# Graph network kernel on one core: bias in the square root, another split of the casts, weights in PSUM, and the index checks at the end of the prologue

## The chip, the cores and the metric

The kernel runs on 1 core of a Trainium2 chip (trn2). Its engines work side by side, each through its own queue in order: TensorE (PE, with its weight loads shown apart as PEld), VectorE (DVE), ScalarE (ACT), GpSimd (POOL, here only issuing gathers) and SyncE (SP, issuing DMAs). They wait for each other through semaphores. The metric is device time in microseconds (us) of one execution; lower is better. Three runs of the kernel before gave 2130.35, 2138.08 and 2155.67 us, median 2138.08.

## What is computed

A pre-norm residual block of two graph layers over 6250 nodes of 128 features and 106250 edges sorted by destination. Edges are drawn at random and come in both directions, with one loop for each node.

```python
h = jnp.maximum(_layernorm(x, axis=-1), 0.0)
x = x + _L0_gnn_ref(h, edge_index, edge_weight, edge_attr_128, W_msg, W_self)
#   msg = edge_weight * (h_i[dst] + h_j[src] + edge_attr @ W_e); agg = segment_sum(msg, dst)
#   returns agg + h @ W_self
h = jnp.maximum(_layernorm(x, axis=-1), 0.0)
x = x + _L1_gnn_ref(h, edge_index, W1_l, b1_l, W1_r, W2_l, b2_l, W2_r)
#   two mean-aggregating convolutions: mean @ W_l.T + b_l + x @ W_r.T, a relu between, log_softmax behind
# _layernorm: m = mean(x); v = var(x); return (x - m) / jnp.sqrt(v + eps), eps = 1e-5
```

## The kernel before, in words

Nodes are padded to 49 blocks of 128. Everything that is added up by destination is a matmul against a 0/1 (or weighted) matrix that DVE builds from indices.

**Prologue** (`common_*`, L354 to L474). DVE counts where the edge windows of each node begin, then runs ten **check** instructions (L381 to L390) on the index table: whether edges are sorted, whether a node has too many edges for the fast path, and so on. It sums them into `vt`; PE adds `vt` over the partitions (L453), and DVE copies the result into `flag` (L422). Then come seven chunks of the layer norm of x: DVE makes mean and variance (`stats`), ACT the square root and the scaling (`root`, `apply`), DVE the reciprocal with one refinement (`scale`). After the third chunk DVE reads gathered destination rows (L426 to L431) and gives POOL the positions for 13 further gathers. Each engine then reads `flag` and branches (`choose`, L468): a slow general path if a check failed, else the fast path (`direct`). DVE's first work in the fast path is `slots` (L721) and `windows` (L739 to L751), SP's is `cnt_out` (L756, L758), then the edge rows for the first groups (L825).

**Sum and count stage**, about 110 to 1375 us. The fast path is a list of tasks. A planner written in Python gives each a tick, with small offsets (`LAG`, `LAG2`), sorts by tick, and each engine runs its own tasks in that order. Groups of 1536 edges are gathered by POOL (`load_group`, L852) and summed by PE (`level1`, L877). Meanwhile `hot` makes matrices of ones and zeros on DVE in bf16: `Rt` (L1198), `Jt` (L1209), and, for the nodes of the last 13 blocks, three weighted products (L1206): ew in three bf16 parts `wp`, times `Rt`. PE multiplies them (`count`, L1231 to L1235), and ACT empties the counts (L1247) into `Cb` (uint8, stored to `c_d`) or `Mt`. In one block after another `block_sum`, `block_flip`, `block_mix` and `block_norm` make the layer-0 result and its norm. `block_mix` on DVE ends with the variance (L1055) and `shifted` (L1061: ve = variance + eps), ACT takes the square root of `ve` (L1071); `block_norm` on DVE has the reciprocal rs, a refinement rs·(1.5 − 0.5·ve·rs²) in three instructions (L1087, L1092, L1096), and the bias (L1100), then ACT's relu (L1106).

**Dense stage**, about 1375 us to the end: the two convolutions. The count matrix is read back as uint8 (`load_counts`, `Ut`), in pieces of 7 source blocks for 4 destination blocks (or 2, in one chunk of ten). Each piece is cast to fp32r in two units (`cast`): the first holds 4 of the 7 source blocks (2048 elements in each partition), the second 3 (1536 elements). There are 280 units. `unit_by` (L1316) says which engine casts which: of every five units ACT has the second and the fourth, DVE the rest. `Kt` has 4 slots (NK), so unit t may be cast once `dense` has used unit t − 4. `dense` (L1419) multiplies 8 (or 6) times per unit, hi and lo part of the features. The last 11 blocks are done by gathers instead (`gather`, L1458; `gather1`, L1493; `gather_sum`, L1538). `take` (L1435), `apply_w` (L1614, L1626), `give` (L1129, L1137) and `give_r` (L1149, L1156) finish each block of a layer; the second layer adds the softmax (L1632, L1651, L1665, L1684).

PSUM has `pc` (four banks) and `ps[0]` to `ps[3]`. In `ps[3]` columns 0 to 97 hold the row 0..195 in bf16 that `hot` compares with; layer 1 of `give_r` uses columns 256 to 383 of the same bank, in the dense stage.

## Time and profile before

| | |
|---|---|
| median of three runs | 2138.08 us (2130.35 to 2155.67) |
| profiled execution | 2137.86 us, of which the span is 2135.9 us |
| PE busy | 1390.9 us (65%) |
| PE weight loads | 1090.6 us (51%) |
| DVE busy | 1055.1 us (49%), 2116 instructions |
| ACT busy | 720.3 us (34%), 1202 instructions |
| POOL busy | 1042.0 us (49%) |
| mean granted TensorE clock | 0.82 of full speed |

Times in the rows are from the start of the span. Busy times of a group are in us, the mean of one instruction in ns; behind the next bar is how long the engine sat idle just before these instructions, and behind each arrow who ended that. "issue" means that nothing was seen to be waited for, "remote" that the releaser is unknown.

### The profile page before, as it was taken

Reading aid. Unit: us, or ns where it says so; the run is one execution under the profiler, and the core shown is the slowest. Engines: PE = TensorE matmul, PEld = TensorE weight load, DVE = VectorE, ACT = ScalarE, POOL = GpSimd, SP = SyncE. Lnnn points to the kernel's source line nnn. Section 1 sums busy time; section 2 is a strip of 40 time slices with the busy share of each in tenths; the row PEclk is TensorE's granted clock in tenths of the full one; section 3 lists DMA queues with packets and bytes.
Section 4 is the critical chain, followed back from the end, with each engine's and each line's share of the span. In section 5 each row is a group of like instructions: output and inputs, shape, how many; then the busy total and the mean of one; then the engine's idle time right before and its main releaser. Section 6 shows DMA issues by size and latency. Waiting matters only on the chain. (4 is left out here: it accounts for less than half of the span.)

```text
span 2135.9 us, 27420 instructions
## 1 busy us (share of the span) xinstructions
PE 1390.9 (65%) x9615; PEld 1090.6 (51%) x9615; DVE 1055.1 (49%) x2116; ACT 720.3 (34%) x1202; POOL 1042.0 (49%) x1044
## 2 busy tenths in 40 slices
PE   0246665565656666765666554568886896888887
PEld 0134554454545554554555433356665675666666
DVE  6544445445345545544445454334443354555556
ACT  4122323333233333333233444323332333343334
POOL 4755244444444444444435446247665514666660
PEclk9966778777778888887778767679998897988889
DMA  7335233333333334343323334545554555555544
GB/s 226 96 94 167 80 92 100 109 117 104 94 100 114 102 117 118 102 119 97 93 90 110 119 120 139 148 115 165 158 155 116 142 157 148 161 144 163 154 136 117
DMA packets 320510, 266.99 MB, mean 125 GB/s; under 512 B 32329, under 2 KB 297956, under 8 KB 320372
## 3 DMA queue, kind: packets, MB, share of 16 engines
q1 hardware_dynamic: 272708, 189.44, 30.0%
q0 software_dynamic: 33552, 69.34, 11.9%
q10 hardware_dynamic: 14112, 6.43, 1.0%
q8 instruction: 80, 1.31, 0.3%
q14 instruction: 58, 0.48, 0.1%
HBM read 212.08 MB, written 53.00 MB: 124 GB/s over the span
## 5 line engine op out<-in xcount | busy, mean ns | idle before, releaser
L852 POOL DMA_INDIRECT Dt<-h_d,idx x624 | 610.5, 978 | 699.9 <-PE ps L877 510.1
L1458 POOL DMA_INDIRECT Dg<-g_d,idx x390 | 405.2, 1039 | 318.0 <-issue 109.1
L1419 PE MATMUL pc<-Kt,hi 128*128 128x512 f32 (+1 forms) x980 | 415.7, 427 | 20.0 <-issue 12.6
L1419 PE MATMUL pc<-Kt,lo 128*128 128x512 f32 (+1 forms) x980 | 397.5, 409 | 5.0 <-issue 4.8
L1247 ACT ACTIVATE Cb<-pc 128x784 uint8<-128x784 f32 x304 | 244.5, 823 | 286.9 <-remote 168.3
L1235 PE MATMUL pc<-Jt,Rt 128*128 128x196 bf16 x1216 | 176.2, 281 | 224.3 <-ACT Cb L1247 156.2
L1352 DVE CAST Kt<-Ut 128x2048 fp32r<-128x2048 uint8 (+3 forms) x168 | 234.6, 1403 | 71.1 <-PE pc L1419 43.5
L1235 PEld LDWEIGHTS pc<-Jt,Rt 128*128 128x128 bf16 x1216 | 114.2, 109 | 278.3 <-issue 231.7
L1419 PEld LDWEIGHTS pc<-Kt,hi 128*128 128x128 f32 x980 | 202.3, 206 | 68.5 <-issue 23.2
L1419 PEld LDWEIGHTS pc<-Kt,lo 128*128 128x128 f32 x980 | 201.4, 205 | 44.0 <-issue 8.0
L1209 DVE TENSOR_TENSOR Jt<-ps,keyT 128x1568 bf16<-128x1568 bf16 x204 | 196.8, 970 | 48.9 <-remote 33.0
L1354 ACT ACTIVATE Kt<-Ut 128x1536 fp32r<-128x1536 uint8 (+3 forms) x112 | 181.5, 1622 | 77.1 <-PE pc L1419 43.1
L1275 PE MATMUL ps<-Mt,H 128*128 128x128 f32 x1274 | 183.5, 304 | 14.3 <-issue 14.1
L1275 PEld LDWEIGHTS ps<-Mt,H 128*128 128x128 f32 x1274 | 174.2, 218 | 19.4 <-issue 18.7
L1247 ACT ACTIVATE Mt<-pc 128x784 f32<-128x784 f32 x104 | 84.8, 823 | 241.6 <-PE pc L1233 124.6
L1206 DVE TENSOR_TENSOR RW<-Rt,wp 128x1024 bf16<-128x1024 bf16 x104 | 67.3, 689 | 162.0 <-PE pc L1233 91.6
L1231 PE MATMUL pc<-Jt,Rt 128*128 128x196 bf16 x416 | 112.9, 271 | 51.3 <-ACT Mt L1247 25.3
L1198 DVE TENSOR_TENSOR Rt<-ps,remT 128x2048 bf16<-128x2048 bf16 x102 | 124.2, 1217 | 33.4 <-remote 20.0
L877 PE MATMUL ps<-Dt,Sw 128*32 128x257 f32 x1248 | 100.8, 464 | 54.5 <-ACT Pt L887 18.4
L1156 DVE TENSOR_TENSOR rt<-ps,bia 128x128 f32<-128x128 f32 x98 | 28.4, 290 | 185.3 <-remote 110.5
L1232 PE MATMUL pc<-Jt,RW 128*128 128x196 bf16 x416 | 112.4, 270 | 9.8 <-issue 9.8
L1233 PE MATMUL pc<-Jt,RW 128*128 128x196 bf16 x416 | 112.7, 271 | 6.5 <-issue 6.4
(155 smaller groups left out, 1641.9 us busy)
## 6 DMA issues: line engine op xcount, KB each, us to landing
Ut<-c_d SPq DMA_DIRECT2D x126, 448.0 KB
Dt<-in_ea SPq DMA_DIRECT2D x208, 192.0 KB
c_d<-Cb SPq DMA_DIRECT2D x38, 784.0 KB
Dq<-in_ea SPq DMA_DIRECT2D x77, 192.0 KB
Dt<-h_d,idx POOLq DMA_INDIRECT x624
g_d<-ht ACTq DMA_DIRECT2D x98, 64.0 KB
r_d<-rt SPq DMA_DIRECT2D x98, 64.0 KB
sp<-g_d SPq DMA_DIRECT2D x14, 448.0 KB
```

Of the source, the lines that this page charges most:

```text
L852: e.indirect_dma_start(Dt[:, s, t, 0:128], None, h_d, bass.IndirectOffsetOnAxis(idx[:, c:c + 1], 0))\
L1198: link(e, e.tensor_tensor(pairs(R), every(ip[:, 0:128], 16), each(remT[:, 8 * k:8 * k + 16, :], 64), ALU.is_equal))
L1209: e.tensor_tensor(pairs(Jt[:, i % NJ, :, :]), every(ip, 8), each(keyT[:, 8 * k:8 * k + 8, :], 98), ALU.is_equal).then_inc(s_jr, 1)
L1231: e.matmul(dst, own, J, start=True, stop=False)
L1233: last = e.matmul(dst, RW[:, m % 2, 1, w, :], J, start=False, stop=True)
L1235: last = e.matmul(dst, own, J, start=True, stop=True)
L1247: e.activation(dst.rearrange("p q (w d) -> p w q d", d=4), src.rearrange("p w (q d) -> p w q d", d=4), ACT.Copy).then_inc(s_ce, 1)
L1275: last = e.matmul(ps[2][:, 0:128], H[:, q, :], Mt[:, q, :], start=(q == 0), stop=(q == NB - 1))
L1352: e.tensor_copy(dst, src).then_inc(s_kv, 1)
L1354: e.activation(dst, src, ACT.Copy).then_inc(s_ka, 1)
L1419: last = e.matmul(pc[:, k % 2, 0:n], part[:, q, :], Kt[:, t % NK, j - q0, 0:n], start=(x == 0 and t % 2 == 0 and j == 0 and part is hi), s ...
L1458: e.indirect_dma_start(Dg[:, s, t, :], None, (g1_d, g2_d)[L], bass.IndirectOffsetOnAxis(idx[:, c:c + 1], 0)).then_inc(s_gg[s], 16)
```

## The change

Four edits.

1. **eps as a bias.** A tile `epst` holds eps. `block_mix` drops `shifted`: the variance itself releases ACT, whose square root takes eps as its bias operand. `block_norm` keeps three refinement instructions, with eps added inside the first.
2. **Casts.** `unit_by` alternates, so ACT casts each first unit (4 of the 7 source blocks) and DVE each second unit (3 of 7).
3. **Weights in PSUM.** Once in four `hot` steps DVE copies the three parts of the weights for those steps into `ps[3]` (96 fp32 columns), and the three products read them there. `give_r` of layer 1 moves from `ps[3]` to `ps[2]`.
4. **Checks last.** The ten check instructions, PE's sum and the flag copy now stand behind the last chunk of the layer norm.

```diff
@@ prologue, DVE
+            e.memset(epst[:, :], EPS).then_inc(s_ep, 1)
             e.tensor_tensor(wv[:, 13:26], cnt[:, :], con[:, CC2:CC2 + NWC], ALU.is_gt)
-            e.scalar_tensor_tensor(wv[:, 26:29], chk[:, KL:KL + 3], -31.0, chk[:, KF:KF + 3], ALU.add, ALU.is_gt)
...
-            e.tensor_reduce(vt[:, :], wv[:, 0:33], AX.X, ALU.add).then_inc(s_v, 1)
+            def checks():
+                e.scalar_tensor_tensor(wv[:, 26:29], chk[:, KL:KL + 3], -31.0, chk[:, KF:KF + 3], ALU.add, ALU.is_gt)
...
+                e.tensor_reduce(vt[:, :], wv[:, 0:33], AX.X, ALU.add).then_inc(s_v, 1)
@@
                 if c + 1 < 7:
                     stats(c + 1)
-                if c == 1:
-                    e.wait_ge(s_vp, 1)
-                    e.tensor_copy(flag[0:1, 0:1], ps[2][0:1, 0:1]).then_inc(s_flag, 1)
                 scale(c)
...
+            checks()
+            e.wait_ge(s_vp, 1)
+            e.tensor_copy(flag[0:1, 0:1], ps[2][0:1, 0:1]).then_inc(s_flag, 1)
@@ block_mix
             def variance(e):
                 e.wait_ge(s_t2, n + 1)
-                e.bn_aggr(mv[:, i, 0, :], st[:, i, 0, :]).then_inc(s_t3, 1)
-
-            def shifted(e):
-                e.wait_ge(s_t3, n + 1)
                 if n >= 2:
                     e.wait_ge(s_q2, n - 1)
-                e.tensor_scalar(ve[:, i, 0:1], mv[:, i, 0, 1:2], EPS, None, ALU.add).then_inc(s_x1, 1)
+                e.bn_aggr(mv[:, i, 0, :], st[:, i, 0, :]).then_inc(s_x1, 1)
@@ act
-                e.activation(sd[:, i, 0:1], ve[:, i, 0:1], ACT.Sqrt).then_inc(s_q2, 1)
+                if n == 0:
+                    e.wait_ge(s_ep, 1)
+                e.activation(sd[:, i, 0:1], mv[:, i, 0, 1:2], ACT.Sqrt, bias=epst[:, 0:1]).then_inc(s_q2, 1)
@@ block_norm: three instructions for three
-                e.scalar_tensor_tensor(tm[:, i, 0:1], rs[:, i, 0:1], ve[:, i, 0:1], rs[:, i, 0:1], ALU.mult,
-                                       ALU.mult).then_inc(s_t5, 1)
+                e.tensor_scalar(tm[:, i, 0:1], mv[:, i, 0, 1:2], EPS, rs[:, i, 0:1], ALU.add, ALU.mult)\
+                    .then_inc(s_t5, 1)
...
-                e.tensor_scalar(tm[:, i, 0:1], tm[:, i, 0:1], -0.5, 1.5, ALU.mult, ALU.add).then_inc(s_t6, 1)
+                e.tensor_scalar(tm[:, i, 0:1], tm[:, i, 0:1], rs[:, i, 0:1], -0.5, ALU.mult, ALU.mult)\
+                    .then_inc(s_t6, 1)
...
-                e.tensor_tensor(rs[:, i, 0:1], rs[:, i, 0:1], tm[:, i, 0:1], ALU.mult).then_inc(s_t7, 1)
+                e.scalar_tensor_tensor(rs[:, i, 0:1], tm[:, i, 0:1], 1.5, rs[:, i, 0:1], ALU.add, ALU.mult)\
+                    .then_inc(s_t7, 1)
@@ give_r
-            o = (0, 3)[L]
+            o = (0, 2)[L]
@@ hot
+                    if m % 4 == 0:
+                        pair = wp[:, :, 8 * m:8 * m + 32, :].rearrange("p a w two -> p a (w two)").bitcast(F32)
+                        link(e, e.tensor_copy(ps[3][:, 256:352].rearrange("p (a w) -> p a w", w=32), pair))
                     for part, to in ((1, RW[:, m % 2, 0, :, :]), (2, RW[:, m % 2, 1, :, :]), (0, own)):
-                        e.tensor_tensor(pairs(to), pairs(own), each(wp[:, part, 8 * m:8 * m + 8, :], 64), ALU.mult)
+                        e.tensor_tensor(pairs(to), pairs(own), each(wpp[:, part, 8 * (m % 4):8 * (m % 4) + 8, :], 64), ALU.mult)
@@ who casts
-        unit_by = ["act" if t % 5 in (1, 3) else "dve" for t in range(4 * NI)]
+        unit_by = [("act", "dve")[t % 2] for t in range(4 * NI)]
```

The order on DVE at the end of the prologue. Before, the last chunk's `scale` stands last ahead of the branch:

```order
L408 TENSOR_TENSOR tm<-tm,ve 128x7
L409 TENSOR_SCALAR tm<-tm 128x7
L412 TENSOR_TENSOR rs<-rs,tm 128x7
L413 SCALAR_TENSOR_TENSOR nm<-mv,rs 128x7
L470 TENSOR_LOAD flag
```

and in the changed kernel the checks (`ck`, `wv`, `vt`) and the flag stand between:

```order
L419 SCALAR_TENSOR_TENSOR nm<-mv,rs 128x7
L387 SCALAR_TENSOR_TENSOR wv<-chk 128x3
L388 TENSOR_TENSOR wv<-chk,con 128x1
L389 TENSOR_TENSOR wv<-chk,con 128x1
L390 TENSOR_TENSOR ck<-chk 128x831
L391 TENSOR_REDUCE wv<-ck 128x1
L392 TENSOR_SCALAR ck<-chk 128x831
L393 TENSOR_SCALAR ck<-chk 128x831
L394 TENSOR_TENSOR ck<-ck 128x831
L395 TENSOR_REDUCE wv<-ck 128x1
L396 TENSOR_REDUCE vt<-wv 128x1
L437 CAST flag<-ps 1x1
```

So nothing but the flag moved past the norm; it goes out after the last chunk and no longer during the second.

The order on DVE where the dense stage goes from its first layer to its second (`Kt` casts, `ut` of `apply_w`, `rt` of `give_r`, `aT` of `take`). Before:

```order
L1352 CAST Kt<-Ut 128x1536
L1626 SCALAR_TENSOR_TENSOR ut<-pc,invc,rl 128x128
L1352 CAST Kt<-Ut 128x1536
L1156 TENSOR_TENSOR rt<-ps,bia 128x128
L1352 CAST Kt<-Ut 128x1536
L1352 CAST Kt<-Ut 128x2048 x2
L1435 COPY aT<-pc 128x512
```

In the changed kernel:

```order
L1361 CAST Kt<-Ut 128x1536
L1635 SCALAR_TENSOR_TENSOR ut<-pc,invc,rl 128x128
L1361 CAST Kt<-Ut 128x1536
L1162 TENSOR_TENSOR rt<-ps,bia 128x128
L1361 CAST Kt<-Ut 128x1536 x2
L1444 COPY aT<-pc 128x512
```

Two casts of 2048 elements left this piece of DVE's queue and one of 1536 came in. On ACT at the same place (`hi` is the high part of the features). Before:

```order
L1354 ACTIVATE Kt<-Ut 128x2048
L1389 ACTIVATE hi<-sp 128x896 x2
L1354 ACTIVATE Kt<-Ut 128x1536
L1389 ACTIVATE hi<-sp 128x896
L1354 ACTIVATE Kt<-Ut 128x1536
```

In the changed kernel:

```order
L1363 ACTIVATE Kt<-Ut 128x2048
L1398 ACTIVATE hi<-sp 128x896
L1363 ACTIVATE Kt<-Ut 128x2048
L1398 ACTIVATE hi<-sp 128x896
L1363 ACTIVATE Kt<-Ut 128x2048
```

ACT's casts are all of the larger form, and stand closer together.

## Rows read from the trace of the kernel before

**Rows 1.** Windows: length; busy us (instructions) of PE, PEld, DVE, ACT, POOL; clock; DMA

```profile
113.00:1128.00 1015.00, 632.93 (x5308) 517.06 (x5298) 506.45 (x1049) 326.07 (x572) 447.57 (x461) 0.78 0.36 107
1375.00:2136.00 761.00, 609.57 (x3262) 472.76 (x3254) 370.24 (x623) 268.81 (x403) 405.24 (x390) 0.89 0.51 144
```

**Rows 2.** Timeline of DVE in the prologue: start us, us, instruction, idle before

```profile
7.58 0.16 DVE L381 SCALAR_TENSOR_TENSOR wv<-chk 128x3 f32<-128x3 int32 x1
...
13.01 0.19 DVE L390 TENSOR_REDUCE vt<-wv 128x1 f32<-128x33 f32 x1
...
29.09 1.88 DVE L426 TENSOR_TENSOR rcm<-rows,con 128x1664 f32<-128x1664 int32 x1
...
49.30 0.17 DVE L413 SCALAR_TENSOR_TENSOR nm<-mv,rs 128x7 f32<-128x7 f32 x1 [1.04 <-DVE rs L412]
54.45 1.02 DVE L721 TENSOR_TENSOR drel<-dix 128x831 f32<-128x831 int32 x1 [4.99 <-issue]
```

**Rows 3.** Timeline of SP, PE and ACT behind the prologue

```profile
84.78 29.14 SPq L825 DMA_DIRECT2D Dt<-in_ea  x16
...
90.76 2.80 PE L877 MATMUL ps<-Dt,Sw 128*32 128x257 f32 x24 [7.38 <-DVE Sw L833]
...
111.39 0.39 ACT L887 ACTIVATE Pt<-ps 128x257 f32<-128x257 f32 x1 [29.20 <-remote]
```

**Rows 4.** Groups by form, the casts: count, busy us, mean ns, idle before

```profile
L1352 DVE CAST Kt<-Ut 128x1536 fp32r<-128x1536 uint8 x74 | 129.1, 1746 | 20.2 <-PE pc L1419 13.9 <-remote 4.5 <-issue 1.9
...
L1354 ACT ACTIVATE Kt<-Ut 128x2048 fp32r<-128x2048 uint8 x50 | 95.3, 1907 | 33.7 <-PE pc L1419 24.0 <-issue 6.5 <-DMA Ut<-c_d 3.2
L1352 DVE CAST Kt<-Ut 128x2048 fp32r<-128x2048 uint8 x76 | 93.6, 1232 | 47.5 <-PE pc L1419 26.3 <-remote 18.2 <-issue 2.6
L1354 ACT ACTIVATE Kt<-Ut 128x1536 fp32r<-128x1536 uint8 x52 | 76.5, 1476 | 33.9 <-remote 21.1 <-PE pc L1419 11.7 <-issue 1.1
```

**Rows 5.** Chain that ended last: two units of the dense product

```profile
1994.89 1.87 PE pc L1419 x8
1996.98 1.40 PE pc L1419 x6
```

**Rows 6.** Waits of PE from 1375 us on: us in total, times, longest

```profile
PE pc L1419 <- issue: 17.3, 19, 5.9
...
PE pc L1419 <- DVE Kt L1352: 3.7, 1, 3.7
...
PE pc L1419 <- ACT Kt L1354: 2.9, 2, 2.3
```

**Rows 7.** Groups by form, the bf16 products, the block chain and a copy into PSUM

```profile
L1209 DVE TENSOR_TENSOR Jt<-ps,keyT 128x1568 bf16<-128x1568 bf16 x204 | 196.8, 970 | 48.9 <-remote 33.0 <-PE pc L1235 13.3
...
L1206 DVE TENSOR_TENSOR RW<-Rt,wp 128x1024 bf16<-128x1024 bf16 x104 | 67.3, 689 | 162.0 <-PE pc L1233 91.6 <-remote 69.8
...
L1106 ACT ACTIVATE ht<-x,nm,rs 128x128 f32<-128x128 f32 x49 | 23.9, 487 | 6.7 <-DVE nm L1100 6.7
L1646 ACT ACTIVATE ht<-ut 128x128 f32<-128x128 f32 x49 | 15.1, 308 | 58.3 <-issue 30.9 <-DVE ut L1626 27.3
...
L1061 DVE TENSOR_SCALAR ve<-mv 128x1 f32<-128x1 f32 x49 | 7.5, 154 | 1.9 <-issue 0.2
...
L727 DVE COPY ps<-i 128x98 f32<-128x98 f32 x1 | 0.3, 264 | 0.0
```

**Rows 8.** Timeline of DVE and POOL side by side, at two places

```profile
715.43 1.28 DVE L1206 TENSOR_TENSOR RW<-Rt,wp 128x1024 bf16<-128x1024 bf16 x2
715.82 2.32 POOL L852 DMA_INDIRECT Dt<-h_d,idx  x1 [0.30 <-issue]
...
1481.25 1.43 DVE L1352 CAST Kt<-Ut 128x2048 fp32r<-128x2048 uint8 x1 [0.57 <-PE pc L1419]
...
1481.93 1.55 POOL L1458 DMA_INDIRECT Dg<-g_d,idx  x1 [0.30 <-issue]
```

**Rows 9.** Groups, POOL's gathers of the dense stage: count, busy us, mean ns, idle before

```profile
L1458 POOL DMA_INDIRECT Dg<-g_d,idx x390 | 405.2, 1039 | 318.0 <-issue 109.1 <-DMA g_d<-ht 100.3 <-PE ps L1493 83.8
```

More of the change, by code:

```diff
@@ L222, in build @@
         ones = sb("ones", [128, 128], F32)
+        epst = sb("epst", [128, 1], F32)
         st = sb("st", [128, 2, 7, 6], F32)
@@ L232, in build @@
         ip = ps[3][:, :].bitcast(BF16)[:, 0:196]
+        wpp = ps[3][:, :].bitcast(BF16)[:, 512:704].rearrange("p (a w two) -> p a w two", w=32, two=2)
         cnt = sb("cnt", [128, NWC], F32)
@@ L330, in build @@
         s_sq = sem("s_sq")
+        s_ep = sem("s_ep")
         s_rs = sem("s_rs")
@@ L380, in common_dve @@
             e.tensor_tensor(wv[:, 13:26], cnt[:, :], con[:, CC2:CC2 + NWC], ALU.is_gt)
[L381 to L390 removed]
+            def checks():
+                e.scalar_tensor_tensor(wv[:, 26:29], chk[:, KL:KL + 3], -31.0, chk[:, KF:KF + 3], ALU.add, ALU.is_gt)
+                e.tensor_tensor(wv[:, 29:30], chk[:, KG:KG + 1], con[:, CLB:CLB + 1], ALU.is_lt)
+                e.tensor_tensor(wv[:, 30:31], chk[:, KH:KH + 1], con[:, CUB:CUB + 1], ALU.is_gt)
+                link(e, e.tensor_tensor(ck1[:, 0:831], chk[:, KA:KA + 831], chk[:, KA + 1:KA + 832], ALU.is_gt))
+                e.tensor_reduce(wv[:, 31:32], ck1[:, 0:831], AX.X, ALU.add)
+                e.tensor_scalar(ck2[:, 0:831], chk[:, KA:KA + 831], 2, None, ALU.arith_shift_right)
+                link(e, e.tensor_scalar(ck3[:, 0:831], chk[:, KB:KB + 831], 2, None, ALU.arith_shift_right))
+                link(e, e.tensor_tensor(ck1[:, 0:831], ck2[:, 0:831], ck3[:, 0:831], ALU.is_equal))
+                link(e, e.tensor_reduce(wv[:, 32:33], ck1[:, 0:831], AX.X, ALU.add))
+                e.tensor_reduce(vt[:, :], wv[:, 0:33], AX.X, ALU.add).then_inc(s_v, 1)
             def stats(c):
@@ L689, in build @@
                              "s_qe", "s_mm")]
-        s_t1, s_t2, s_t3, s_t4, s_t5, s_t6, s_t7 = [sem(f"s_t{i}") for i in range(1, 8)]
+        s_t1, s_t2, s_t4, s_t5, s_t6, s_t7 = [sem(f"s_t{i}") for i in (1, 2, 4, 5, 6, 7)]
         s_h, s_pt, s_pv, s_pr, s_pq = [sem(n) for n in ("s_h", "s_pt", "s_pv", "s_pr", "s_pq")]
@@ L1070, in act @@
                     e.wait_ge(s_r2, n - 1)
-                e.activation(sd[:, i, 0:1], ve[:, i, 0:1], ACT.Sqrt).then_inc(s_q2, 1)
-            task("block_mix", pe=pe, dve=[product, add, moments, variance, shifted], sp=[sp], act=[act])
+                if n == 0:
+                    e.wait_ge(s_ep, 1)
+                e.activation(sd[:, i, 0:1], mv[:, i, 0, 1:2], ACT.Sqrt, bias=epst[:, 0:1]).then_inc(s_q2, 1)
+            task("block_mix", pe=pe, dve=[product, add, moments, variance], sp=[sp], act=[act])
         def block_norm(b):
@@ L1107, in act @@
                     .then_inc(s_h, 1)
-            task("block_norm", dve=[inverse, newton1, newton2, newton3, bias], act=[act])
+            task("block_norm", dve=[inverse, ratio, newton, refined, bias], act=[act])
         turn_of = {}
```

14 lines of the change are left out of this document (3 added, 11 removed).

## The prediction, made before the changed kernel had run

> **What bounds the kernel now.** I read the busy shares of the page first: PE 65%, DVE 49%, POOL 49%, ACT 34%. No engine is full, so the question is whose waits end last. The windows cut the run into stages [rows 1]. In the sum and count stage PE works 633 of 1015 us at a mean granted clock of 0.78, DVE 506, POOL 448, ACT 326. In the dense stage PE works 610 of 761 us at clock 0.89, DVE 370, POOL 405, ACT 269. The chain that ended last then shows the dense stage as one unit of the product after another on PE: 8 matmuls in 1.87 us, 6 in 1.40 [rows 5], so a pair of units takes PE 3.27 us when nothing holds it. The casts that feed these units are not late: PE stood before the dense product 3.7 us for a DVE cast and 2.9 us for an ACT cast in the whole stage, and 17.3 us for nothing that the profile shows [rows 6]. So PE with its queue order and its clock sets the dense stage, and each of the four edits touches an engine that mostly has time. The exception is the prologue, where the engines work one after the other and DVE is the one that all wait for.
>
> **Checks last.** The ten instructions run from 7.58 to 13.20 us (13.01 + 0.19) [rows 2], 5.62 us. They leave there and come back behind the norm, which ended at 49.47 (49.30 + 0.17). DVE's work is the same, but two things are new. First, DVE gets to L426 5.62 us earlier, at 23.5, and needs the 13 gathered rows there. At 29.09 they had landed, since L426 shows no idle; when before that, no row says. So this may take back anything between 0 and 5.62 us; the gathers are issued one by one by POOL up to about the same time, so I take 3.7. Second, the flag needs PE's small sum and comes back; two short instructions like those of 0.17 and 0.19 us in [rows 2], with the hops between them, are some 0.6 us, and were hidden under the norm before. Behind the flag stands the branch: slots began 4.98 us after the norm's end (54.45 − 49.47) and will again. DVE's fast path begins later by 0.6 + 3.7 = 4.3 us, with ends of 0.6 and 6.2. What is queued behind it: the windows, then SP's round trip of the counts, then SP's edge rows at 84.78 and PE's first group at 90.76 [rows 3]; all move by the same. The other four engines took the branch early before and now pay it behind the flag too, but ACT, PE and SP have nothing to do before DVE's tables anyway, and POOL waits for the normed rows to be stored, which come earlier by up to 2 us. There is a hole behind this: PE's first group is done at 93.6 by its rows, and ACT, which only waits for it, moves at 111.39. What holds it for 18 us is not shown. If that is bound to a time and not to PE, the delay vanishes in it. Ends: 0 and +6.2 us; I take **+4**.
>
> **eps as bias.** Out goes L1061, 0.154 us in a chain of 49 blocks [rows 7]: 7.5 us if each were on the path. But ACT's root now reads its bias from a tile. The nearest rows: a relu of 128x128 with scale and bias from tiles takes 487 ns (L1106), the same with none 308 (L1646), so 179 for two operands, 90 ns for one. Net 0.154 − 0.090 = 0.064 us a block, 3.1 us for all; ends −7.5 (operand free) and +1.3 (operand 0.179). The refinement keeps its three instructions. The chain of a block is spread over several ticks and PE goes on with counts meanwhile, so I take a third: **−1**. The Trainium skill ("ScalarE: Activation LUTs", What ACT_TABLE_LOAD costs) says that each [128,1] pointer operand adds about 93 ns to an ACTIVATE, which speaks against calling this edit a pure saving. By that rule the trace agrees with its 90, and the net is 0.061 a block.
>
> **Weights in PSUM.** 13 copies come in. The nearest row is the copy of 98 columns into the same bank, 0.264 us (L727), so 3.4 us, 4 with the wait behind each. They stand ahead of the first product of a block; DVE was idle 162 us before those products, so most of the copies' time is there, but the copy starts behind the wait for PE, not in it. Ends 0 and +4, I take **+1**. The products themselves: 1024 elements in 689 ns from SBUF, and 1568 in 970 with one operand in PSUM (L1209), both about 0.52 ns an element over 150, so reading PSUM changes nothing. What the edit could give is POOL's: a gather beside the products took 2.32 us [rows 8]. But POOL worked 448 of 1015 us in this stage, and its gathers run ahead of PE. I take 0 for that. `give_r` in another bank waits for a reader that is long gone: 0.
>
> **The casts.** 280 units, 140 to each engine; 14 of each are in the two-block chunk. Before, DVE spent 129.1 us on 74 units of 1536 and 93.6 on 76 of 2048; ACT 76.5 on 52 and 95.3 on 50 [rows 4]. After, DVE has 126 of 1536 × 1.746 = 220 us in place of 222.7; ACT 126 of 2048 × 1.907 = 240 us in place of 171.8. So DVE sheds 3 us and ACT takes on 68 us. The reason is in the means: DVE needs 1746 ns for 1536 elements and 1232 for 2048, so the part it keeps is the one it does badly. In time: a cast of unit t may begin when unit t − 4 is done and is needed three units later, 1.87 + 1.40 + 1.40 = 4.67 us at least. ACT's 1.91 fits with 2.8 us to spare, DVE's 1.75 with 2.9. ACT rises from 269 to some 337 of 761 us, still under half. Ends: −24 (all 23.9 us of PE's waits before the dense product gone) and +26 (below); I take **0**. The Trainium skill ("VectorE: DVE Perf Modes", Mode 2×_2P) says that a copy or cast gets two elements a cycle only where the outermost dims of source and destination are both even, or odd and equal. The source here is three source blocks and the destination one run of 1536, so by that rule the 1536 form is slow, and the trace agrees: 1.14 ns an element against 0.60. Were it as fast as the 2048 form (0.92 us), DVE would shed 106 us; by the row it sheds 3.
>
> **Sum.** 2137.86 (profiled execution; the span of 2135.9 and 1.96 around it; the median of the three runs is 2138.08, 0.2 above) + 4 − 1 + 1 + 0 = 2141.9, **2142 us**, no change to speak of. One per cent is 21 us, about what can be told from no change here, as the three runs themselves lie 25 us apart.
>
> **Rivals.**
> *A, relief.* With DVE never casting twice in a row (it does before: three casts, then `aT`), the block work between the casts comes sooner and PE's stops shrink; also no cast of DVE holds POOL any more: beside a 2048 cast a gather took 1.55 us where the mean is 1.04 [rows 8, 9]. The Trainium skill ("SBUF — State Buffer", Who interferes with whom) has such a two-port cast and a GpSimd instruction shut each other out. For it: DVE was idle 47.5 us before 2048 casts. Against: the gathers waited 83.8 us for PE's slots [rows 9], so POOL is ahead. Price: the 23.9 us of stops before the dense product, and some clock that PE gets back: 2142 − 27 = 2115 us. Chance 0.20.
> *B, slower: ACT becomes late.* ACT's cast of 1.91 us begins when a short unit (1.40 us) does, and ends 0.5 us behind it; relu, transposed copies and exp wait behind it in ACT's queue. 76 more casts are of this kind (126 − 50). If each cost PE 0.5 us, +38; ACT turns the run slower by 1% when 42 of them do. I price it at two thirds of +38, and the sum: 2142 + 26 = 2168 us. Against: the room of 2.8 us, and ACT's low share. Chance 0.13.
> *C, the products run at half rate out of PSUM.* At DVE's slow rate (1.14 ns an element) a product takes 1.17 in place of 0.69 us, ×156 = +75 us on DVE; with half of it on the path, 2142 + 37 = 2179. Against: L1209. Chance 0.03.
> *Forecast*: 0.64.
>
> **How the numbers follow.** The forecast's own range: 2138 − 8 to 2138 + 14 from the ends of the three small terms (0 to 6.2, −7.5 to 1.3, 0 to 4), and 5 us on each side for runs of the same kernel: 2125 to 2157. With A at the low end and B at the high end, 2110 to 2168 leaves C and the far parts of A and B, under 2 in 10. Faster by over 1% needs A: 0.19. Slower by over 1%: B and C, 0.15, with a little for the sum of small delays. Same: 0.66.
>
> **What would show it.** Right: slots begins at 57 to 59 us in place of 54.45, and edge rows at 87 to 91; about 60 us more of cast time on ACT, with DVE's within 5 us of before; the root at about 285 ns; products at 0.68 to 0.70 us; gathers of the dense stage closer to one time each. Wrong: a dense stage shorter than 761 us by over 20 us with PE's stops gone (A), or longer with "ACT Kt" high among PE's waits (B); products at 1.2 us (C); ahead of 113 us, a first group of PE that does not move.

## The result, and the profile after

The changed kernel took 2228.04 us (median of 10 runs, 2221.84 to 2236.61) against 2135.55 us (10 runs, 2126.06 to 2155.67): a ratio of 1.0419, with a 95% interval from 1.038 to 1.0459. It is 92 us slower, which is beyond the predicted range of 2110 to 2168 us. Its profiled execution took 2232.29 us, with a span of 2230.4 us. The ratios in this document leave out the executions of a kernel that were over 1.5% slower than its fastest, so a ratio can differ a little from the quotient of the two medians beside it.

The kernel before and the changed kernel pass the same marks at different times, so I compare stretches that hold about the same work. The window view of the changed kernel, with the columns of [rows 1]:

```profile
121.00:1161.00 1040.00, 633.53 (x5280) 523.89 (x5278) 501.26 (x1018) 327.97 (x570) 442.74 (x463) 0.78 0.35 103
1410.00:2230.00 820.00, 621.65 (x3252) 480.38 (x3252) 363.49 (x588) 338.96 (x430) 373.15 (x390) 0.86 0.47 134
```

The dense stage went from 761 us [rows 1] to 820 us, 59 us more. The marks at its start and at the end of the prologue (113 and 121 us) are rough. Two instructions fix them: DVE's first `Rt`, and the last `Pt` that ACT copies ahead of the dense stage. Each pair of lines has the kernel before first:

```profile
112.86 1.22 DVE L1198 TENSOR_TENSOR Rt<-ps,remT 128x2048 bf16<-128x2048 bf16 x1
115.20 1.22 DVE L1204 TENSOR_TENSOR Rt<-ps,remT 128x2048 bf16<-128x2048 bf16 x1
```
```profile
1375.40 0.38 ACT L887 ACTIVATE Pt<-ps 128x257 f32<-128x257 f32 x1 [0.47 <-PE ps L877]
1408.81 0.38 ACT L893 ACTIVATE Pt<-ps 128x257 f32<-128x257 f32 x1 [2.20 <-PE ps L883]
```

So the prologue gives 2.3 us, the sum and count stage 31 (33.4 − 2.3), with the same busy time on PE in the part shown, and the dense stage 61 (94.5 more in the span, less 33.4).

The groups by form of the changed kernel, in the columns of [rows 4]:

```profile
L1467 POOL DMA_INDIRECT Dg<-g_d,idx x390 | 373.1, 957 | 409.9 <-PE ps L1502 189.0 <-issue 109.1 <-DMA g_d<-ht 106.2
L1363 ACT ACTIVATE Kt<-Ut 128x2048 fp32r<-128x2048 uint8 x126 | 239.7, 1905 | 126.9 <-remote 82.4 <-PE pc L1428 38.8 <-issue 5.5
L1361 DVE CAST Kt<-Ut 128x1536 fp32r<-128x1536 uint8 x126 | 219.5, 1746 | 73.2 <-PE pc L1428 37.6 <-remote 32.7 <-issue 2.7
L1215 DVE TENSOR_TENSOR RW<-Rt,ps 128x1024 bf16<-128x1024 bf16 x104 | 66.7, 682 | 160.9 <-PE pc L1242 99.9 <-remote 60.3
L1075 ACT ACTIVATE sd<-mv,epst 128x1 f32<-128x1 f32 x49 | 14.2, 289 | 18.8 <-DVE mv L1063 17.8 <-issue 0.9
```

The casts cost what the prediction said: ACT's 240 us, DVE's 220. The gathers became shorter, 957 ns in place of 1039 [rows 9], but POOL then waited 189 us for PE and not 84. The square root with its bias from a tile takes 289 ns. The waits of PE in the changed kernel from 1410 us on (us in total, times, longest):

```profile
PE ps L1155 <- ACT hT L1143: 36.0, 6, 12.8
PE pc L1623 <- DVE aT L1444: 27.9, 7, 7.7
...
PE pc L1428 <- issue: 18.1, 9, 6.1
...
PE pc L1428 <- ACT Kt L1363: 5.2, 5, 2.4
...
PE pc L1428 <- DVE Kt L1361: 2.4, 1, 2.4
```

PE hardly waits for a cast: 7.6 us, against 6.6 before [rows 6]. Its longest waits with a known end are those for the small copies `hT` (ACT) and `aT` (DVE), which stand between the casts in the same two queues: 36 and 28 us. The kernel before, from 1375 us on, in the same view:

```profile
PE ps L1149 <- ACT hT L1137: 18.9, 3, 7.8
...
PE pc L1614 <- DVE aT L1435: 4.8, 4, 2.8
```

One such place in the changed kernel, PE and then DVE (start, us, instruction, idle before):

```profile
1480.91 0.39 PE L1428 MATMUL pc<-Kt,lo 128*128 128x512 f32 x1
1481.14 0.40 PE L1428 MATMUL pc<-Kt,hi 128*128 128x512 f32 x1
1481.38 0.39 PE L1428 MATMUL pc<-Kt,lo 128*128 128x512 f32 x1
1489.46 0.80 PE L1623 MATMUL pc<-W,aT 128*128 128x128 f32 x2 [7.70 <-DVE aT L1444]
```
```profile
1480.50 1.75 DVE L1361 CAST Kt<-Ut 128x1536 fp32r<-128x1536 uint8 x1 [4.34 <-remote]
1488.98 0.42 DVE L1444 COPY aT<-pc 128x256 f32<-128x256 f32 x1 [6.73 <-remote]
1489.33 1.74 DVE L1361 CAST Kt<-Ut 128x1536 fp32r<-128x1536 uint8 x1
```

DVE itself was idle for 6.7 us before that `aT`, and nothing in the trace says for what. The longest wait for `hT`, PE and then ACT, is of the same kind:

```profile
1452.92 0.41 PE L1428 MATMUL pc<-Kt,lo 128*128 128x256 f32 x1
1466.09 0.80 PE L1155 MATMUL ps<-W,hT 128*128 128x128 f32 x2 [12.76 <-ACT hT L1143]
```
```profile
1465.76 0.28 ACT L1143 ACTIVATE hT<-ps 128x128 f32<-128x128 f32 x1 [14.81 <-remote]
```

So these copies were not late because casts stood ahead of them. In all the waits of PE for `hT`, `aT` or `gT` of over 0.5 us in this stage (81 us in total), the engine that made the copy was busy for 12 us and casting for 5; the rest of the time it was idle too.

Such stops are in both kernels. Over the whole span PE has 55 gaps of more than 3.5 us before (422 us in total) and 59 after (492 us). In 16 of them before, and 27 after, PE, DVE and ACT all do nothing for 5 us or more, up to 12. So the trace shows where time is lost, but not which edit loses it.

### The profile page after: what moved, and what is told of

Same layout as the page of the kernel before. It is cut to its first block and busy times, and to the rows that moved or that the text cites. A ratio compares the mean times of both kernels' runs of the same rounds, so it can differ in the third digit from the quotient of the medians.

```text
span 2230.4 us, 27387 instructions
## 1 busy us (share of the span) xinstructions
PE 1410.3 (63%) x9615; PEld 1110.0 (50%) x9615; DVE 1047.9 (47%) x2053; ACT 794.5 (36%) x1230; POOL 1003.5 (45%) x1044
## 5 line engine op out<-in xcount | busy, mean ns | idle before, releaser
L1467 POOL DMA_INDIRECT Dg<-g_d,idx x390 | 373.1, 957 | 409.9 <-PE ps L1502 189.0
L1428 PE MATMUL pc<-Kt,hi 128*128 128x512 f32 (+1 forms) x980 | 420.2, 432 | 28.4 <-issue 16.9
L1363 ACT ACTIVATE Kt<-Ut 128x2048 fp32r<-128x2048 uint8 (+1 forms) x140 | 254.4, 1820 | 136.7 <-remote 82.4
L1361 DVE CAST Kt<-Ut 128x1536 fp32r<-128x1536 uint8 (+1 forms) x140 | 229.5, 1644 | 77.8 <-PE pc L1428 40.3
L1284 PE MATMUL ps<-Mt,H 128*128 128x128 f32 x1274 | 195.7, 315 | 28.0 <-issue 27.6
L1284 PEld LDWEIGHTS ps<-Mt,H 128*128 128x128 f32 x1274 | 185.5, 229 | 34.2 <-issue 33.7
L1204 DVE TENSOR_TENSOR Rt<-ps,remT 128x2048 bf16<-128x2048 bf16 x102 | 123.9, 1215 | 45.6 <-remote 27.6
L1215 DVE TENSOR_TENSOR RW<-Rt,ps 128x1024 bf16<-128x1024 bf16 x104 | 66.7, 682 | 160.9 <-PE pc L1242 99.9
L883 PE MATMUL ps<-Dt,Sw 128*32 128x257 f32 x1248 | 98.5, 458 | 50.4 <-ACT Pt L893 12.4
L1242 PE MATMUL pc<-Jt,RW 128*128 128x196 bf16 x416 | 113.0, 272 | 9.2 <-issue 9.1
L1635 DVE SCALAR_TENSOR_TENSOR ut<-pc,invc,rl 128x128 f32<-128x128 f32 x98 | 34.0, 347 | 176.5 <-PE pc L1623 60.1
```

Source lines behind the costliest of these rows:

```text
L1204: link(e, e.tensor_tensor(pairs(R), every(ip[:, 0:128], 16), each(remT[:, 8 * k:8 * k + 16, :], 64), ALU.is_equal))
L1242: last = e.matmul(dst, RW[:, m % 2, 1, w, :], J, start=False, stop=True)
L1284: last = e.matmul(ps[2][:, 0:128], H[:, q, :], Mt[:, q, :], start=(q == 0), stop=(q == NB - 1))
L1361: e.tensor_copy(dst, src).then_inc(s_kv, 1)
L1363: e.activation(dst, src, ACT.Copy).then_inc(s_ka, 1)
L1428: last = e.matmul(pc[:, k % 2, 0:n], part[:, q, :], Kt[:, t % NK, j - q0, 0:n], start=(x == 0 and t % 2 == 0 and j == 0 and part is hi), s ...
```

## The experiments

Every ratio is against runs of the kernel before on the same chip. Its level differs from group to group: 2135.6 us in the result above, 2100.7, 2107.1, 2140.7, 2105.1 and 2138.0 in the five groups below. So only ratios are compared across groups.

### Each edit alone

Four kernels, each the kernel before with one edit of the diff above and nothing else.

> The kernel before with the alternating split of the casts alone. Theory (casts): the changed kernel lost some 55 us between the first take of the dense stage and the end, and PE there waited 36 us for ACT's hT and 28 us for DVE's aT, so the split alone should give 2180 to 2200 us, with nothing lost ahead of 1409 us, where no cast has run. Rival (bank): the dense stage lost its time because give_r of layer 1 went into the bank of the other users of ps[2]; then this kernel is within 1% of 2136 us. Rival (inherited): the dense stage is slow only because it starts late and out of step with the gathers; then it is also within 1%.

> The kernel before with the ten checks and the flag behind the norm alone. The changed kernel's slots began 6.7 us later (61.18 against 54.45) and its first group on PE 8 us later. Theory (a shift is carried through): 2142 to 2146 us. Rival (a shift grows, since the later stage gets out of step): over 2150. Rival (the hole ahead of the first group's copy on ACT swallows it): 2136 plus or minus 3.

> The kernel before with eps as the square root's bias and the new refinement alone. Theory of the prediction: 49 times 0.154 us less on DVE and 0.091 us more on ACT, a third of it on the path, so 2135 us, the sum and count stage unchanged. Rival (chain): the variance now waits for the root of the block two before, and this stands in DVE's queue one instruction earlier; then the sum and count stage grows and the whole is over 2145 us, the part of the 27 us that the changed kernel lost between 121 and 1410 us.

> The kernel before with the weights of the products in PSUM alone, and with it give_r of layer 1 in ps[2]. Theory of the prediction: 13 copies, 0 to +4 us, so 2136 to 2140. Rival (the 27 us between 121 and 1410 us are this edit's, since each copy stands with a wait on itself in front of the products that PE waits for): 2150 to 2165 us, with the loss ahead of 1409 us. Rival (bank): give_r in ps[2] stalls the dense stage; then the loss lies behind 1759 us, where layer 1's begin.

| alone | median us (before 2100.7) | ratio | 95% interval |
|---|---|---|---|
| casts | 2161.6 | 1.0288 | 1.021 to 1.0366 |
| checks last | 2119.7 | 1.0102 | 1.0025 to 1.0179 |
| eps as bias | 2097.2 | 1.0016 | 0.9963 to 1.0069 |
| weights in PSUM | 2143.2 | 1.021 | 1.0134 to 1.0287 |

eps is worth nothing that can be told from zero. The split is the largest part, as its theory said (2180 to 2200 us was +2.1 to +3.0% of the 2136 us that it was reckoned from), and the two rivals to it (bank, inherited) fall. The checks cost 19 us, more than a delay that is carried through. The weights cost 43 us, some ten times what the prediction had as their upper end. Three of these kernels had only four runs, so these three were repeated below.

The traces of this group show where the time goes. DVE's first `aT` of the dense stage starts at 1379.9 us in only_eps and at 1405.9 in only_psum, so the loss of the weights lies ahead of the dense stage, as one of its rivals had it. From that `aT` to the end it is 720 us in only_eps, 725 in only_psum and 769 in only_casts: the loss of the casts lies in the dense stage. These are single executions.

### The parts of the weights edit, the opposite split, a pure shift

```diff
@@ only_bank: nothing but this
-            o = (0, 3)[L]
+            o = (0, 2)[L]
@@ only_copies: the copy alone; the products still read wp
+                    if m % 4 == 0:
...
+                        link(e, e.tensor_copy(ps[3][:, 256:352].rearrange("p (a w) -> p a w", w=32), pair))
@@ swap: nothing but this
-        unit_by = ["act" if t % 5 in (1, 3) else "dve" for t in range(4 * NI)]
+        unit_by = [("dve", "act")[t % 2] for t in range(4 * NI)]
@@ shift6: behind the last chunk of the norm
+            for _ in range(15):
+                link(e, e.tensor_tensor(dum[:, :], con[:, 0:256], con[:, 0:256], ALU.mult))
```

> The kernel before with give_r of layer 1 in ps[2] alone. If the 2.1% of the PSUM edit is the bank's, this is 2 to 3% slower than the kernel before, with the loss behind the start of the dense stage. If it is the copies' or the products', this is within 0.5%.

> The kernel before with the 13 copies into PSUM alone; the products read SBUF as before and nobody reads the copies. Theory (the copies cost, by the wait that each has on itself): as slow as the whole PSUM edit, 1.5 to 2.5%. Rival (reading the weights out of PSUM costs, by the bank that Rt, Jt and the products then share): within 0.5%. Prediction's term: +4 us at most, 0.2%.

> The kernel before with the opposite split: DVE casts each first unit (2048 elements, 1.23 us), ACT each second (1536, 1.48 us). ACT then casts 126 x 1.476 = 186 us (172 before, 240 in the changed kernel), DVE 126 x 1.23 = 155 us (223 before). Theory (ACT's load of 1.91 us casts makes hT, aT and Kt late): no slower than the kernel before, 0 to -1.5%. Rival (the strict alternation costs, since before ACT had only two of five): 1.5 to 3% slower, like the changed kernel's split. Rival (two-port casts of DVE hold POOL): 126 of them in place of 76 make the gathers longer than 1.04 us each, and the dense stage over 1% slower, with DVE's casts longer than 1.23 us.

> The kernel before with 15 idle products of 256 columns between the norm and the branch, some 6 us of DVE's time in the prologue, about what the checks cost there; nothing else moves. Theory (a delay of the prologue is carried to the end as it is): +6 us, 0.3%. Rival (it grows, as the 1.0% of the checks alone and the 12 us more between 870 and 1100 us in three of the four single edits suggest): +15 to +25 us, 0.7 to 1.2%.

| kernel | median us (before 2107.1) | ratio | 95% interval |
|---|---|---|---|
| only_bank | 2107.8 | 1.0032 | 0.9991 to 1.0073 |
| only_copies | 2112.7 | 1.0053 | 1.0013 to 1.0092 |
| swap | 2109.3 | 1.0006 | 0.9965 to 1.0047 |
| shift6 | 2110.1 | 1.0033 | 0.9999 to 1.0067 |

The opposite split costs nothing, although it alternates just as strictly: the rival "strict alternation costs" falls. It is no faster either, though DVE sheds some 67 us of casts and ACT's rise by 14. Its third rival came half true: the gathers rose to 1123 ns each and the time did not follow. The shift's interval, 0 to +14 us, holds a delay that is carried through (+6) and one that is swallowed; it does not show one that grows.

### The weights again, and which engine's cast time it is

`psum_again` is the same kernel as `only_psum`, in more rounds. `psum_nobank` keeps `give_r` in its bank:

```diff
@@ psum_nobank, against only_psum (the copy goes to columns 384 to 480 with it)
-            o = (0, 2)[L]
+            o = (0, 3)[L]
-        wpp = ps[3][:, :].bitcast(BF16)[:, 512:704].rearrange("p (a w two) -> p a w two", w=32, two=2)
+        wpp = ps[3][:, :].bitcast(BF16)[:, 768:960].rearrange("p (a w two) -> p a w two", w=32, two=2)
@@ swap_actpad, against swap: ahead of ACT's cast
+                    e.activation(dum[:, 0:256], con[:, 0:256], ACT.Copy)
@@ swap_dvepad, against swap: ahead of DVE's cast
+                    e.tensor_tensor(dum[:, 0:256], con[:, 0:256], con[:, 0:256], ALU.mult)
```

Each pad, here and further down, also waits for the previous cast of its own engine.

> The same kernel as only_psum, in more rounds, since its interval reached from 1.3 to 2.9% while the copies alone gave 0.5% and the bank alone 0.3%. If the parts add up and the products cost nothing, 0.8% here; if reading the weights out of PSUM costs by itself, 1.5 to 2.5%.

> Copies and products from PSUM as in the changed kernel, but give_r of layer 1 stays in its bank (the weights lie in other columns of it). Against psum_again it gives the bank's share: the same as psum_again if the bank costs nothing (only_bank gave 0.3%, interval -0.1 to 0.7), 0.3% less otherwise. Against only_copies (0.5%) it gives the share of the products.

> The opposite split of the casts, which cost nothing (ratio 1.0006), with an idle copy of 256 columns on ACT ahead of each of its casts, some 0.4 us, so that ACT's cast takes as long as in the changed kernel (1.9 us, 126 times) but DVE has the fast form. Theory (ACT's time is what costs): +2 to +3% against the kernel before, the same as the changed kernel's split. Rival (DVE's 1.75 us casts behind ACT's 1.9 us ones are needed too): within 0.5%.

> The opposite split with an idle product of 256 columns on DVE ahead of each of its casts, some 0.4 to 0.5 us, so that DVE's cast takes 1.7 us as in the changed kernel and ACT's stay at 1.48. Theory (ACT's time is what costs): within 0.5% of the kernel before. Rival (DVE's): +1.5% or more.

| kernel | median us (before 2140.7) | ratio | 95% interval |
|---|---|---|---|
| psum_again | 2164.4 | 1.0108 | 1.0074 to 1.0142 |
| psum_nobank | 2162.7 | 1.0109 | 1.0082 to 1.0137 |
| swap_actpad | 2149.3 | 0.9999 | 0.9965 to 1.0032 |
| swap_dvepad | 2155.5 | 1.0069 | 1.0034 to 1.0104 |

The weights cost 1.1%, 23 us, and no share of the bank's is to be seen in it: with and without the change of bank it is the same. The first `aT` starts at 1434 and 1432 us in the two, and at 1416 and 1418 in the two pads of the same group, so here too the loss lies ahead of the dense stage. The timeline of DVE in psum_again, at one of the 13 copies:

```profile
192.26 1.22 DVE L1199 TENSOR_TENSOR Rt<-ps,remT 128x2048 bf16<-128x2048 bf16 x1
193.52 0.26 DVE L1208 COPY ps<-wp 128x96 f32<-128x96 f32 x1
193.81 1.28 DVE L1210 TENSOR_TENSOR RW<-Rt,ps 128x1024 bf16<-128x1024 bf16 x2
```

From the copy's start to the next instruction it is 0.29 us (193.81 − 193.52), so 13 of them are 3.8 us of DVE's time. The products take 683 ns where they took 689 [rows 7]. So the direct cost is what the prediction had as its upper end, and the measured one is six times that. The copies alone gave 0.5% with an interval from 0.1 to 0.9%, which holds both 3.8 us and half of the whole; neither its theory (1.5 to 2.5%) nor a loss of nothing fits well. What the products add by reading PSUM is the difference, about 0.6%, and it isn't in their own duration. Where the rest goes wasn't found.

The theory of the casts expected 2 to 3% from `swap_actpad` and got nothing. The groups by form of that kernel:

```profile
L1357 ACT ACTIVATE dum<-con 128x256 f32<-128x256 f32 x140 | 57.2, 409 | 53.0 <-PE pc L1423 28.9 <-issue 12.0 <-remote 8.7
L1358 ACT ACTIVATE Kt<-Ut 128x1536 fp32r<-128x1536 uint8 x126 | 185.5, 1472 | 0.0
```

ACT spends 409 + 1472 = 1881 ns on each cast, as long as the changed kernel's 1905, and 254 us in all. So ACT's time alone isn't the cause. DVE's pad (422 ns, its cast and pad together 1.66 us) costs 0.7%, which is between its theory (0.5% at most) and its rival (1.5% or more).

### Both at once, and the slow form made fast

`casts_again` is `only_casts` in more rounds. `casts_bouter` and `b_outer` change only how DVE's cast walks its two operands, with the changed kernel's split and with the old one:

```diff
@@ casts_bouter, b_outer
                 if unit_by[t] == "dve":
+                    dst = Kt[:, t % NK, 0:q1 - q0, 0:128 * n].rearrange("p q (b d) -> p b q d", d=128)
+                    src = Ut[:, i % NU, 0:n, q0:q1, :]
                     e.tensor_copy(dst, src).then_inc(s_kv, 1)
@@ swap_bothpad, against swap: ahead of DVE's cast and of ACT's
+                    e.tensor_tensor(dum[:, 0:160], con[:, 0:160], con[:, 0:160], ALU.mult)
...
+                    e.activation(duma[:, 0:208], con[:, 0:208], ACT.Copy)
```

> The same kernel as only_casts, in more rounds, as the base for the next two. From the changed kernel's 4.2% less what the other edits gave (1.1% weights, 0.3 to 1% checks, 0 eps), 2.1 to 2.8%; only_casts gave 2.9% (2.1 to 3.7).

> The changed kernel's split alone, but DVE's casts walk source and destination with the four destination blocks outermost, in place of the three source blocks. The Trainium skill (VectorE: DVE Perf Modes, Mode 2x_2P) has the fast mode where the outermost dims are both even. If so here, the cast of 1536 falls from 1.746 to about 0.95 us, and DVE sheds about 100 us. Theory (DVE's slow form in every second unit makes the loss): within 0.7% of the kernel before. Rival (which engine casts which unit, ACT with the long one, makes it): 2% slower or more still.

> The opposite split with an idle instruction ahead of each cast on both engines, ACT 208 columns (0.36 us) and DVE 160 (0.3 us). Theory (both long casts at once leave no engine that can catch up after a stop of PE): 1.5 to 2.5% slower. Rival (times do not matter, but that the 1.87 us unit of PE is fed by the slow engine): at most the 0.7% of DVE's pad alone.

> The kernel before, with its own split, and DVE's casts with the destination blocks outermost. If the form is fast, DVE sheds 74 x 0.8 = 59 us in the dense stage. Theory (DVE off the path there): 0 to -1%. Rival (a cast in the fast form shuts POOL's gathers out, as beside the 2048 form, where they are 1.04 us in the mean against 0.96 in the changed kernel): 0 to +0.5%, with the gathers at 1.1 us or more.

| kernel | median us (before 2105.1) | ratio | 95% interval |
|---|---|---|---|
| casts_again | 2155.9 | 1.025 | 1.0194 to 1.0305 |
| casts_bouter | 2114.4 | 1.0055 | 1.0008 to 1.0103 |
| swap_bothpad | 2119.3 | 1.0062 | 1.0023 to 1.0101 |
| b_outer | 2124.4 | 1.0051 | 1.0012 to 1.0091 |

This settles which cast it is. With the changed kernel's split, and ACT casting the long unit in 1.91 us all the same, a fast form of DVE's cast takes 2.0 of the 2.5% away. The four kernels with either split and either form were timed in one group: old split 0 (slow form) and +0.5% (fast), new split +2.5% (slow) and +0.55% (fast). So neither the slow form in its old place nor the new split with fast casts costs much; the two together do. Groups by form and the window from the first `take` to the end, first of casts_again:

```profile
L1458 POOL DMA_INDIRECT Dg<-g_d,idx x390 | 372.3, 955 | 381.0 <-PE ps L1493 156.5 <-issue 109.1 <-DMA g_d<-ht 107.4
...
L1352 DVE CAST Kt<-Ut 128x1536 fp32r<-128x1536 uint8 x126 | 219.5, 1746 | 67.0 <-PE pc L1419 32.4 <-remote 28.3 <-issue 6.2
```
```profile
L1419 PE MATMUL pc<-Kt,hi 128*128 128x512 f32 x882 | 390.0, 442 | 28.7 <-issue 18.5 <-ACT Kt L1354 6.4 <-DVE Kt L1352 2.2
```
```profile
1388.00:2146.00 758.00, 585.83 (x3128) 455.13 (x3126) 343.12 (x555) 319.26 (x412) 364.06 (x383) 0.88 0.50 138
```

and of casts_bouter:

```profile
L1460 POOL DMA_INDIRECT Dg<-g_d,idx x390 | 411.8, 1056 | 310.4 <-issue 111.8 <-DMA g_d<-ht 106.3 <-PE ps L1495 80.8
...
L1354 DVE CAST Kt<-Ut 128x1536 fp32r<-128x1536 uint8 x126 | 123.1, 979 | 75.9 <-PE pc L1421 45.4 <-remote 20.6 <-issue 9.6
```
```profile
L1421 PE MATMUL pc<-Kt,hi 128*128 128x512 f32 x882 | 380.5, 431 | 24.1 <-issue 10.2 <-ACT Kt L1356 8.3 <-DVE lo L1396 3.2
```
```profile
1392.00:2115.00 723.00, 564.66 (x3128) 440.92 (x3126) 253.41 (x555) 320.59 (x412) 404.45 (x384) 0.89 0.52 145
```

Three things are to be seen. The cast of 1536 elements falls from 1746 to 979 ns by the order of its loops alone. The stage is 35 us shorter (758 − 723), and 21 of these are PE's busy time for the same 3128 matmuls: the same dense product takes 442 ns in the one and 431 in the other. The clock makes this difference: the mean granted clock of the two windows is 0.88 and 0.89, and the middle one of these matmuls is as fast in both (minimum, median and maximum in ns, first of casts_again):

```profile
L1419 PE MATMUL pc<-Kt,hi x932: 277/396/796, 1388.0 to 2133.3; 128*128 128x512 f32 x169, 128*128 128x256 f32 x18
L1421 PE MATMUL pc<-Kt,hi x932: 278/396/797, 1391.9 to 2101.5; 128*128 128x512 f32 x169, 128*128 128x256 f32 x18
```

By the traces' records of the clock it stood at its lower level, 1.2 GHz, for 192 us of the one window and 156 of the other; a dense product that began there took 628 ns in the median, and 394 at the upper level. PE had mostly stopped shortly before the clock fell: a gap of over 2 us stood there at 17 of 27 falls in the one and 17 of 21 in the other. The other 14 us are idle time of PE. They are not in the long stops: over the whole span both kernels have 55 gaps of more than 3.5 us, 418 us in casts_again and 425 in casts_bouter. And the gathers are shortest in the slower kernel: 955 ns beside DVE's slow form, 1056 beside the fast one.

`swap_bothpad` has long casts on both engines (ACT 369 + 1472 = 1.84 us, DVE 323 + 1243 = 1.57 us) and loses 0.6%, no more than DVE's pad alone. The 1.5 to 2.5% that my theory gave did not come, so two long casts side by side are not enough. Either the 0.18 us by which DVE's slow cast is longer still than this cast and pad (1.75 against 1.57) matters, or which unit it feeds, or something in the slow form other than its length; no run here separates these. `b_outer`, with 74 slow casts of the kernel before made fast, is 0.5% slower and not faster. Its casts and gathers, by form:

```profile
L1354 DVE CAST Kt<-Ut 128x1536 fp32r<-128x1536 uint8 x74 | 72.1, 976 | 23.5 <-PE pc L1421 21.6 <-issue 1.8
```
```profile
L1460 POOL DMA_INDIRECT Dg<-g_d,idx x390 | 431.6, 1107 | 300.1 <-issue 114.3 <-DMA g_d<-ht 104.3 <-PE ps L1495 78.9
```

The 57 us that DVE sheds here buy nothing, and the gathers go from 1039 [rows 9] to 1107 ns, as the rival said. Its interval begins at 0.1%, so this loss is hardly told from no change.

### The checks again, and the fast form in the changed kernel

`checks_again` is `only_checks` in more rounds; `after_bouter` is the changed kernel with all four edits and the two lines of `casts_bouter`.

> The same kernel as only_checks, in more rounds. If the four edits add up to 4.2%, with 2.5 for the split and 1.1 for the weights, the checks are worth 0.6% (13 us). Theory (a shift of the prologue is carried to the end as it is): slots begin 5 to 6 us later, 0.3%. Rival (the shift grows): 0.6% or more.

> The changed kernel with all four edits, and DVE's casts with the destination blocks outermost, so that the 1536 form takes 0.98 us and not 1.75. Theory (the slow form makes most of the split's loss): 4.2 less 2.0, so 2.2% slower than the kernel before (1.7 to 2.7). Rival (inside the changed kernel the split's loss comes from ACT's queue): 3.5% or more.

| kernel | median us (before 2138.0) | ratio | 95% interval |
|---|---|---|---|
| checks_again | 2136.4 | 1.0 | 0.9969 to 1.0031 |
| after_bouter | 2170.8 | 1.0146 | 1.0089 to 1.0202 |

The checks cost nothing here, against 1.0% in the first group. The two intervals overlap only from 1.0025 to 1.0031, that is at some 6 us, which is also what the prediction had as its upper end; and the level of the kernel before was another (2138 and 2101 us). I take the one with more runs, but a cost of 6 us isn't excluded. The timelines of checks_again, DVE, PE and ACT, show a place where a delay can vanish:

```profile
27.62 1.89 DVE L425 TENSOR_TENSOR rcm<-rows,con 128x1664 f32<-128x1664 int32 x1
...
59.62 1.03 DVE L723 TENSOR_TENSOR drel<-dix 128x831 f32<-128x831 int32 x1 [4.20 <-issue]
```
```profile
96.21 2.80 PE L879 MATMUL ps<-Dt,Sw 128*32 128x257 f32 x24 [7.67 <-issue]
```
```profile
112.06 0.39 ACT L889 ACTIVATE Pt<-ps 128x257 f32<-128x257 f32 x1 [24.70 <-remote]
```

Slots begin 5.2 us later than before (59.62 against 54.45) [rows 2], PE's first group 5.5 us later (96.21 against 90.76), and ACT's copy of it 0.7 us later (112.06 against 111.39) [rows 3]. The hole of 18 us ahead of that copy has shrunk and taken the delay. It did so in shift6 too (slots at 59.20, the copy at 110.21), and in the changed kernel, where slots are 6.7 us late, PE's first group 8.3 and the copy 2.35 (113.74). One execution each is thin proof: in the kernels whose prologue is unchanged the same copy stands anywhere from 102.9 to 113.3 us.

In the changed kernel the fast form takes the loss from 4.2 to 1.5% of the kernel before, so 2.7% of it (58 us) goes with the slow form in its new place, somewhat more than the 2.0% that it was worth alone. The 2.2% that were expected to be left (1.7 to 2.7) lie just above; the rival of 3.5% or more falls. Of the 1.5% left the weights have 1.1.

## Why the prediction was wrong, point by point

**The casts: 0 foretold (−24 to +26), +53 us measured** (2.5% of 2105). This is the step that failed, and with it the result. The prediction had the durations right: 220 us of 1.746 on DVE, 240 us of 1.907 on ACT. The step that went wrong is "a cast of unit t may begin when unit t − 4 is done and is needed three units later, 4.67 us at least; ACT's 1.91 fits with 2.8 us to spare, DVE's 1.75 with 2.9". That compares a cast with a PE that never stops, one cast at a time, and asks only whether PE waits for `Kt`; the ends of the term were priced in the same way, from PE's stops before the dense product and from the 0.5 us by which ACT would be late. PE still doesn't wait for `Kt` (7.6 us), and yet the stage is 61 us longer. The waits for `hT`, `aT` and `gT` grew in its place (from 24 to 82 us in the views of the waits, stops included), but ACT and DVE were mostly idle in them, so they are no queue of casts either. The prediction also weighed DVE's load as a sum ("DVE sheds 3 us") and so found nothing, although it had read that the 1536 form is the one that DVE does badly. The sum did not change, but its place did: every second unit is now a slow cast of DVE, with ACT's long one on the other side. What the runs show is that the loss goes with this slow form in this place (2.5% with it, 0.55% without) and that 21 of the 35 us between those two kernels are PE's busy time at a lower clock. By what path a cast that PE does not wait for costs this is open.

**Rival B had the sign and not the cause.** It said that ACT becomes late behind casts of 1.91 us, and priced that at +26. `swap_actpad` gave ACT the same time and lost nothing, and `casts_bouter` left ACT as it is and lost only 0.55%. It is DVE's 1.75 us form in every second unit. Whether ACT's long units are needed beside it isn't shown: no run has the slow form of DVE in every second unit with short casts on ACT, and `swap_bothpad`, with long casts on both engines but no slow form, lost only 0.6%.

**Rival A** named a relief for POOL, and the relief came: the gathers went from 1039 to 957 ns. It was worth nothing, since POOL waited for PE's slots instead (189 us in place of 84), as the words against it had said. The rule of the Trainium skill that was named there ("SBUF — State Buffer", Who interferes with whom) goes with these rows: 957 ns beside the slow form alone, 1050 to 1139 ns where all of DVE's casts are of a fast form.

**The rule on the form of the cast** was weighed rightly: the Trainium skill ("VectorE: DVE Perf Modes", Mode 2×_2P) asks for outermost dims that are both even, or odd and equal. With four destination blocks outermost on both sides the cast took 976 to 979 ns; the prediction had 0.92 us for that case. It was used only to say that DVE sheds nothing, where it also offered a way to take most of the changed kernel's loss back.

**Weights in PSUM: +1 foretold (0 to +4), +23 us measured.** The parts were right one by one: the bank costs nothing that can be seen, the copies are 3.8 us of DVE's time, the products 6 or 7 ns shorter, and rival C (half rate) is false. The sum of parts isn't the whole: the stage before the dense one grew by 31 us in the changed kernel with no engine much busier. Mis-sized is the term "most of the copies' time is there" in DVE's idle time; what makes up the 19 us that go beyond the copies stays open.

**Checks last: +4 foretold (0 to +6.2), 0 measured (−7 to +7) in the longer series, +1.0% in the shorter.** The slots were foretold at 57 to 59 us and began at 61.18 in the changed kernel; the edge rows were foretold at 87 to 91 and went out at 91.95. The timeline of the changed kernel's DVE:

```profile
27.59 1.89 DVE L429 TENSOR_TENSOR rcm<-rows,con 128x1664 f32<-128x1664 int32 x1 [1.81 <-DMA rows<-in_dsr,c1i]
...
50.87 0.17 DVE L419 SCALAR_TENSOR_TENSOR nm<-mv,rs 128x7 f32<-128x7 f32 x1
50.95 0.16 DVE L387 SCALAR_TENSOR_TENSOR wv<-chk 128x3 f32<-128x3 int32 x1
56.85 0.15 DVE L437 CAST flag<-ps 1x1 int32<-1x1 f32 x1 [0.28 <-PE ps L459]
61.18 1.02 DVE L727 TENSOR_TENSOR drel<-dix 128x831 f32<-128x831 int32 x1 [4.18 <-issue]
```

The gathered rows arrived at 27.6, so that only 1.5 us of the 5.6 came back there, and stalls took that too: the norm ended at 51.0, where it had ended at 49.5 in the kernel before. The step that the prediction left between two ends ("what holds it for 18 us is not shown; if that is bound to a time and not to PE, the delay vanishes in it") seems to have gone to its lower end: ACT's copy behind that hole moved by 2.35 us of 6.7.

**eps: −1 foretold, 0.2% either way measured** (1.0016, 0.9963 to 1.0069). The root takes 289 ns where 285 were foretold. That is right as far as it can be measured.

**The sum.** Slow form in its new place 2.7%, weights 1.1, checks and eps 0, and 0.4 that the intervals cover: 4.2%. By the kernels with one edit each it is 2.5 + 1.1, so 0.6 is left. The upper end of the range came from B's price for the casts, +26. That bound was worked out from ACT's 0.5 us, and was no bound of anything that DVE could do. A slip of the sum itself changed nothing: the upper ends of the three small terms (6.2, 1.3 and 4) make 11.5 us and not 14.

No kernel of these was faster than the kernel before. Eps as a bias (1.0016), the opposite split (1.0006), the same with ACT's pad (0.9999) and the checks last (1.0 in the longer series) can't be told from it.

## What to carry to other kernels

When a split of work between two in-order queues changes, don't stop at the sum of each engine, or at the wait for the item that moves: look at where each slow instruction lands. That the item itself is never waited for proves nothing. An operation in a slow form that costs nothing in one place (74 casts of it here) can cost 2% in another (126, each beside the other engine's longest). And a loss can show as busy time: of the 35 us between two kernels that differ only in that cast, 21 were the same matmuls, run at a lower mean clock.
